# A recommendation model on one core: a third PSUM bank for transposed rows, and one engine for the pair copies

## The edit

`ROW_BANKS` is 3: units of transposed rows go round three banks. The bank for that comes from the top: `top1_ps` and `top2_ps` become two parts of one bank, and the dense part of layer 1 waits for the last round's sigmoid in place of its first relu. In groups 0 to 6 ScalarE makes all 16 copies of each half group, VectorE none; in the last group both still share them. The spare products of the last group change: two each ahead of chunks 7 and 10 come in (128 columns each), two of 256 columns go, and ahead of the very last layer 1 there is one of 256 columns where there were two.

```diff
@@ -39,6 +39,7 @@
 PART = -(-SPARSE // SPLIT)
 PAIR_ROWS = SLOT * SPLIT
 
+ROW_BANKS = 3
 BATCH_QUADS = 8
 BANK_QUADS = 4
 BATCHES = GROUP // QUAD // BATCH_QUADS
@@ -127,9 +128,10 @@
         def ps(name, banks):
             return ctx.enter_context(nc.psum_tensor(name, [P, banks * BANK], fp32))
 
-        rows_T = [ps(f"rows_T{i}", 1) for i in range(2)]
+        rows_T = [ps(f"rows_T{i}", 1) for i in range(ROW_BANKS)]
         products = [ps(f"products{h}", BATCH_QUADS // BANK_QUADS) for h in range(BATCHES)]
-        top1_ps, top2_ps = ps("top1_ps", 1), ps("top2_ps", 1)
+        top_ps = ps("top_ps", 1)
+        top1_ps, top2_ps = top_ps[:, 0:TURN], top_ps[:, TURN:BANK]
 
         first_raw = sb("first_raw", [P, 2], i32)
         first_wrap, first_in = sb("first_wrap", [P, 1], i32), sb("first_in", [P, 1], i32)
@@ -283,22 +285,15 @@
                     b += group * GROUP
                     ins = nc.vector.tensor_copy(
                         fields[:, b:b + n, 1 + f:1 + f + nf],
-                        rows_T[v % 2][:, col:col + n * nf].rearrange("p (n f) -> p n f", f=nf))
+                        rows_T[v % ROW_BANKS][:, col:col + n * nf].rearrange("p (n f) -> p n f", f=nf))
                 ins.then_inc(fields_ready, 1)
-
-            def pairs_in(group, h):
-
-                dve.wait_ge(multiplied, BATCHES * group + h + 1)
-                take_pairs(nc.vector.tensor_copy, group, h, PLACES[:8]).then_inc(taken_dve[h], 1)
 
             fields_in(0, 0)
             for group in range(LAST):
                 fields_in(group, 1)
                 fields_in(group, 2)
-                pairs_in(group, 0)
                 fields_in(group, 3)
                 fields_in(group + 1, 0)
-                pairs_in(group, 1)
             fields_in(LAST, 1)
             fields_in(LAST, 2)
             dve.wait_ge(multiplied, BATCHES * LAST + 1)
@@ -327,7 +322,7 @@
             def pairs_in(group, h):
 
                 act.wait_ge(multiplied, BATCHES * group + h + 1)
-                take_pairs(nc.scalar.copy, group, h, PLACES[8:]).then_inc(taken_act[h], 1)
+                take_pairs(nc.scalar.copy, group, h, PLACES).then_inc(taken_act[h], 1)
 
             def relu1(i):
 
@@ -404,13 +399,15 @@
 
                 c0, c1 = units_of(group)[u]
                 v = unit_number(group, u)
-                if v >= 2 and first == 0:
-                    pe.wait_ge(fields_ready, v - 1)
+                if v >= ROW_BANKS and first == 0:
+                    pe.wait_ge(fields_ready, v - ROW_BANKS + 1)
                 for k in range(c0 + first, min(c0 + first + blocks, c1)):
                     c = group * GROUP_CHUNKS + k
-                    block_T = rows_T[v % 2][:, (k - c0) * P:(k - c0 + 1) * P]
+                    block_T = rows_T[v % ROW_BANKS][:, (k - c0) * P:(k - c0 + 1) * P]
                     if k > c0 and (group in BUSY_GROUPS or (group == LAST and u == 0)):
                         keep_busy(block_T, 1)
+                    if group == LAST and k in (7, 10):
+                        keep_busy(block_T, 2)
                     pe.wait_ge(gathered[c], 16)
                     ins = nc.tensor.transpose(block_T, rows[:, c, :], w[:, IDENT:IDENT + P])
                     if k == c1 - 1:
@@ -424,7 +421,6 @@
                 for q in range(q0, quads_after(units[u][1])):
                     h, at = divmod(q, BATCH_QUADS)
                     if at == 0 and group > 0:
-                        pe.wait_ge(taken_dve[h], group)
                         pe.wait_ge(taken_act[h], group)
                     n = QUAD * SPARSE
                     col = at // BANK_QUADS * BANK + at % BANK_QUADS * n
@@ -451,7 +447,7 @@
 
                 lo, hi = HEADS[i]
                 if i > 0:
-                    pe.wait_ge(top1_ready, i)
+                    pe.wait_ge(probs_ready, i)
                 nc.tensor.matmul(top1_ps[:, 0:hi - lo], w[:, TW1X:TW1X + T1],
                                  fields[:, lo:hi, 0], start=True, stop=False)
 
@@ -462,7 +458,8 @@
                 if g0 == 0:
                     for h in range(BATCHES):
                         more = hi == BATCH and h == 1
-                        pe.wait_ge(taken_dve[h], hi // GROUP)
+                        if hi == BATCH:
+                            pe.wait_ge(taken_dve[h], 1)
                         pe.wait_ge(taken_act[h], hi // GROUP + 3 * more)
                 for g in range(g0, g1):
                     ins = nc.tensor.matmul(top1_ps[:, 0:hi - lo], wp[:, g, :], pairs[:, g, at:at + hi - lo],
@@ -523,28 +520,23 @@
             multiply(LAST, 1)
             layer2(ROUNDS - 1)
             transposes(LAST, 2)
-            pe.wait_ge(taken_dve[1], LAST)
             pe.wait_ge(taken_act[1], LAST)
-            spare = top1_ps[:, 0:BANK]
-            pe.wait_ge(top1_ready, ROUNDS)
-            keep_busy(spare, 1, WIDE)
             multiply_late(2, 1, 0, 6)
             transposes(LAST, 3, 0, 1)
             multiply_late(2, 1, 6)
             layer3(ROUNDS - 1)
             transposes(LAST, 3, 1, 1)
-            keep_busy(spare, 1, WIDE)
             multiply_late(3, 1, 0, 5)
             transposes(LAST, 4)
             multiply_late(3, 1, 5)
-            pe.wait_ge(taken_dve[0], GROUPS)
+            pe.wait_ge(taken_dve[0], 1)
             pe.wait_ge(taken_act[0], GROUPS)
             multiply_late(4, 1)
             transposes(LAST, 5)
             layer1_dense(ROUNDS)
             multiply_late(5, 2)
-            pe.wait_ge(probs_ready, ROUNDS)
-            keep_busy(top2_ps, 2, WIDE)
+            pe.wait_ge(taken_act[1], LAST + 1)
+            keep_busy(products[1], 1, WIDE)
             layer1(ROUNDS)
             layer2(ROUNDS)
             layer3(ROUNDS)
```

## The computation

```python
h = relu(dense_x @ bw1 + bb1)                      # 13 -> 256
x_bottom = relu(h @ bw2 + bb2)                     # 256 -> 128
sparse_embs = emb_tables[field_idx, sparse_x]      # 26 rows of 128 per sample
combined = concatenate([x_bottom[:, None, :], sparse_embs], axis=1)
interactions = einsum('bfd,bgd->bfg', combined, combined)
x_int = interactions[:, rows, cols]                # 27 * 26 / 2 = 351
x_final = concatenate([x_bottom, x_int], axis=-1)
t = relu(x_final @ tw1 + tb1)                      # -> 128
t = relu(t @ tw2 + tb2)                            # -> 64
return sigmoid(t @ tw3 + tb3)                      # -> 1
```

## The kernel as it stood

| | |
|---|---|
| time, median of 3 (lowest, highest) | 148.04 us (145.25, 152.03) |
| the profiled execution's own time | 145.91 us |
| its span | 144.1 us |
| TensorE, VectorE, ScalarE, GpSimd busy | 106.6, 56.2, 41.1, 98.5 us |
| granted TensorE clock, mean | 0.786 |
| GpSimd issues the last gather at | 132.32 us of the span |
| the last copies from `products` to `pairs` end at | 138.76 us of the span |
| gather, issue to landing (median) | 2.5 us |

### Its profile

The page is one execution under the profiler, slowest core; times in us unless marked ns, Lnnn a source line. Parts: engine busy times, 40 slices in busy tenths (PEclk is TensorE's granted clock), DMA queues, the critical chain, the costliest instruction groups (busy, mean ns, idle before and its releaser), DMA issues.

```text
span 144.1 us, 1768 instructions
## 1 busy us (share of the span) xinstructions
PE 106.6 (74%) x594; PEld 83.8 (58%) x594; DVE 56.2 (39%) x221; ACT 41.1 (29%) x156; POOL 98.5 (68%) x108
## 2 busy tenths in 40 slices
PE   2996594774785966776889985774975986789892
PEld 1345382563684854555668953553864854787671
DVE  1813062261617162261707162261617162264520
ACT  4311040040505061040505062040505061046632
POOL 0877777777777777777777777777777777777000
PEclk9999959555579999655555999555579999689999
DMA  3622111222221112222222112122112112222000
GB/s 51 224 55 52 50 43 55 55 59 55 57 55 52 51 47 55 55 59 55 55 55 53 42 50 55 55 55 59 55 52 52 46 52 59 55 55 55 18 0 1
DMA packets 3940, 7.78 MB, mean 54 GB/s; under 512 B 1998, under 2 KB 1998, under 8 KB 3932
## 3 DMA queue, kind: packets, MB, share of 16 engines
q0 software_dynamic: 3328, 6.82, 18.3%
q1 hardware_dynamic: 578, 0.82, 1.9%
q10 hardware_dynamic: 26, 0.04, 0.1%
HBM read 7.67 MB, written 0.00 MB: 53 GB/s over the span
## 4 chain that ended last, share of the span: by engine, by line
POOL 58%; issue 20%; PE 9%; DMA 6%; DVE 4%; ACT 1%; SPq 0%
POOL rows L241 58%; DMA rows<-table,row_index 4%; PE top_ps L468 2%; DVE pairs L188 2%; PE products L432 2%; PE rows_T L415 2%; DMA raw<-index_base 2%; PE products L445 1%; DVE fields L284 1%; PE top_ps L400 1%; PE top_ps L479 0%; PE top_ps L486 0%; DVE wrapped L256 0%; DVE row_index L259 0%; SPq L220 0%
## 5 line engine op out<-in xcount | busy, mean ns | idle before, releaser
L241 POOL DMA_INDIRECT rows<-table,row_index x103 | 97.2, 944 | 31.4 <-issue 30.8
L415 PE MATMUL rows_T<-w,rows 128*128 128x128 f32 x104 | 37.8, 373 | 30.1 <-DMA rows<-table,row_index 29.8
L188 ACT COPY pairs<-products 32x56 f32<-32x56 f32 x120 | 29.1, 243 | 72.0 <-PE products L432 66.2
L284 DVE COPY fields<-rows_T 128x494 f32<-128x494 f32 (+9 forms) x86 | 22.6, 313 | 65.1 <-PE rows_T L415 64.6
L432 PE MATMUL products<-fields 128*128 128x104 f32 x240 | 44.9, 351 | 0.0
L432 PEld LDWEIGHTS products<-fields 128*128 128x128 f32 x240 | 43.3, 270 | 1.3 <-issue 1.2
L415 PEld LDWEIGHTS rows_T<-w,rows 128*128 128x128 f32 x104 | 18.2, 177 | 43.8 <-DMA rows<-table,row_index 40.2
L188 DVE COPY pairs<-products 32x56 f32<-32x56 f32 x120 | 28.9, 241 | 13.0 <-PE products L432 11.3
L400 PE MATMUL rows_T<-w 128*128 128x128 f32 x78 | 18.1, 322 | 0.0
L400 PEld LDWEIGHTS rows_T<-w 128*128 128x128 f32 x78 | 15.8, 250 | 0.6 <-issue 0.6
L468 PE MATMUL top_ps<-pairs,wp 128*128 128x128 f32 (+1 forms) x70 | 9.3, 275 | 0.4 <-DVE pairs L188 0.4
(11 more groups left out here) (26 smaller groups left out, 23.0 us busy)
## 6 DMA issues: line engine op xcount, KB each, us to landing
rows<-table,row_index POOLq DMA_INDIRECT x103, 2.5
wp<-pair_weights SPq DMA_DIRECT2D x1, 448.0 KB, 3.8
w<-weights SPq DMA_DIRECT2D x1, 291.5 KB, 3.2
raw<-index_base SPq DMA_DIRECT2D x1, 58.5 KB, 2.3
db<-dense_bw ACTq DMA_DIRECT2D x1, 39.0 KB
first_raw<-first_index_base SPq DMA_DIRECT2D x1, 1.0 KB, 2.1
rows<-table,first_index POOLq DMA_INDIRECT x1, 2.7
out<-probs SPq DMA_DIRECT2D x1, 2.0 KB
```

What stands on the lines that cost most here:

```text
L188: last = copy(dst[SLOT * j:SLOT * (j + 1), h, s, 0:g1 - g0], src[SLOT * s:SLOT * (s + 1), s, g0:g1])
L241: nc.gpsimd.indirect_dma_start(rows[:, c, :], None, table, bass.IndirectOffsetOnAxis(row_index[:, group, k:k + 1], 0)).then_inc(gathered[c ...
L284: ins = nc.vector.tensor_copy(fields[:, b:b + n, 1 + f:1 + f + nf], rows_T[v % 2][:, col:col + n * nf].rearrange("p (n f) -> p n f", f=nf))
L415: ins = nc.tensor.transpose(block_T, rows[:, c, :], w[:, IDENT:IDENT + P])
```

## Forecast, written ahead of the run

The prediction took GpSimd's 103 gathers to bound the kernel, with only the tail able to move. Its terms, +2.0 + 0.4 - 0.3 = +2.1 us and some of the clock term, led from 148.04 to 150.2 us, range 146.5 to 152.8.

## Measured

New time over old: 1.0648, so slower.

| | before | after |
|---|---|---|
| time, median of 10 runs each | 145.70 us | 154.71 us |
| ratio, 95% interval | | 1.0648 (1.0603 to 1.0693) |
| the profiled execution's own time | 145.91 us | 154.88 us |
| its span | 144.1 us | 152.5 us |
| VectorE, ScalarE busy | 56.2, 41.1 us | 29.1, 67.7 us |

A forecast was written before the change was run, and what follows sets the result against it.

The forecast's parts named there:

- the wait: Tail, last full group: ScalarE alone needs 4.08 us for 16 copies, so the top's first layer starts at about 130.2: +2.0 us.
- where gathers set the pace: Groups 1 to 6: TensorE waits for gathers, so a third bank and a freer VectorE bring nothing to the end.
- the clock term: Behind the wait before 130.2: 20 to 30 products at 66 ns more, +1.5 us; given a third, so +0.5 us.
- the small terms: Tail: four new spare products on the chain, +0.4 us; one wide spare less ahead of the last layer 1, -0.3 us.
- the other side: Tail: clock stays higher, products of 3.33 us shrink to 2.3, freed VectorE saves another microsecond: 145 us; faster by over 2%, 0.08.

## Looking back

### Why the prediction was wrong: the wait was sized rightly, the clock behind it was not

**The main cause.** The change took 154.71 us against 145.70. It moves 8 of the 16 copies of a half group from VectorE to ScalarE. For the last full half group ScalarE then ends at 129.82 us where both ended at 127.93; TensorE stands without work for 2.46 us ahead of layer 1 of the last full round (the first top layer of the last group but one), and behind that the granted clock is at 1.2 GHz, where it was at 2.4 GHz before. This lower clock is the largest part of the loss. With 12 spare products (matmuls whose result nobody uses) put into that wait of the changed kernel, the clock behind it stayed at 2.4 GHz until about 141 us and the kernel took 151.05 us. The copies alone, with nothing else of the change, took 153.94 us against 145.23 by the median (three of four runs at 154 to 155, one at 149.84); with 12 spare products in the wait they took 148.23 against 145.68.

**The parts, from the traces.** The store of the result is issued at 150.90 us where it was at 142.54, 8.36 us later. Layer 1's late start is 1.78 us of this. From layer 1 to the store it is 20.93 us, against 14.35 before. The changed kernel with its copies shared as before, whose trace has the clock at 2.4 GHz there, took 15.40 us for the same instructions. So 1.05 us is what the new order of the spare products costs, and 5.53 us is the lower clock. These are differences of single executions, and so estimates. The two kernels with the copies alone agree: 20.28 us at the lower clock, 14.35 with the 12 spares in the wait and the clock high.

**Right: nothing is to be had where gathers set the pace.** The prediction said that a freer VectorE and a third bank bring nothing in groups 1 to 6. VectorE's busy time fell from 56.2 to 29.1 us, and the last gather was issued at 132.28 us, 132.32 before.

**Right: the wait.** It forecast 16 copies in 4.08 us and layer 1 at 130.2 us, 2.0 us late. Measured: 4.00 us, 129.97 us, 1.78 us late.

**Wrong: the clock term.** The prediction gave a lower clock behind the wait a third of a chance and 1.5 us: "20 to 30 products at 66 ns more". The chance was too low: all ten runs of the changed kernel took 153.99 us or more, its profile shows the fall, and with the copies alone three runs of four were at 153.8 to 155.0 us. The price was too low in both factors. The 208 ns of a `products` instruction, from which the 66 ns come, were read where the clock was low for part of the time only (0.50, then 0.78); with it low throughout, 8 of them took 1.98 us, 248 ns each, which is 105 more than at the higher clock (1.14 us). And the clock was low for most of TensorE's work to the end, from about 130 to 137 us and from 140 us on: some 90 recorded instructions and not 20 to 30. The last layer 1 took 3.22 us (1.75 before). Measured, the term was 5.5 us.

The Trainium skill, "TensorE: Matmul & The Clock Gate", section "What's actually happening", says that "the default state is throttled, and activity releases the throttle." The traces agree behind the wait: granted 0.97 in the 2 us in which TensorE had next to no work, 0.50 in the 6 us behind it, and 1.00 there once 12 spare products filled the wait. They do not show it for the second fall, at 140 us, ahead of which TensorE was busy for 1.80 of 2 us.

**Wrong: the small terms.** The prediction put +0.4 us for four more spares and -0.3 us for one fewer at the end, +0.1 together. At the higher clock the traces show 1.05 us and nothing. Two of the new spares take 0.71 us, not 0.4. They stand ahead of the transposes for which VectorE's copy waits, where the old ones of 256 columns, which the prediction left out of its sum, stood behind them and filled TensorE's wait for that copy. The one fewer at the end gives nothing back, as the last layer 1 then waits 0.39 us for the last copies. In the timed runs the new banks and spares without the moved copies gave a ratio of 1.0075 (0.9997 to 1.0152), which 1.05 us fits. The banks took no part: with them and the old spares the stretch from layer 1 to the last `products` is 9.21 us, as before.

**A second fall of the clock is not explained.** With VectorE helping again for that one half group the kernel took 148.70 us, ratio 1.0236. The wait and the first low stretch were gone, yet the clock was at 0.53 on average from 136 us on. The changed kernel with 12 spares in the wait shows it too (151.05 us), and so does one run of it with the old spares put back (149.17 us). The first of these kernels and the one with all copies shared have the same work behind layer 1, for 8.2 us with the same pieces at the same distances, and only one of the two traces shows the fall. So neither the spares nor the banks decide it alone, and what does stays open. From layer 1 to the store it costs 1.9 to 2.4 us, by the traces with this fall alone against those without a fall (17.72 and 17.29 against 15.40 us with the new spares, 16.72 against 14.35 with the old).

**The base.** The prediction started from 148.04 us, the median of three runs; ten runs gave 145.70. Its own terms, +2.1 and +0.5 for the clock, make 2.6 us, of which it took 2.2, or 1.5%. Its upper end of 152.8 us was 4.8 us above its base, and the measured loss is 9.0 us: it lies beyond the range by the size of the loss, not by the base. The faster kernel that it named as the other side, 145 us with the clock high through the tail, did not come in any run.

### What to carry to other kernels

Where TensorE has only one late engine to wait for, a new wait of 2 us on the chain that ends the kernel has two prices: itself, and the matmul work behind it if the clock falls. Price the second as the whole of the work to the end, not as a few instructions, and give it the better half of the chances if the same trace already shows a fall after a shorter gap (here after 1.60 us). Take that price from rows at the lower clock throughout. Balance moved work by the latest deadline: giving back 8 of the 112 moved copies gave back 4.1 of the 6.5 points. Where the wait can't be removed, fill it: 24 matmul instructions of no use took the changed kernel from 154.71 to 151.05 us. And put such instructions behind the work that another engine waits for, not ahead of it: that order alone was 1.05 us here.

### What the runs showed of the hardware

- ScalarE's copies of 32x56 from PSUM took the same time alone as beside VectorE: 16 in 4.00 us (250 ns each) and 8 in 2.04 us (255 ns each). Reading PSUM side by side with VectorE cost ScalarE nothing here. The Trainium skill, "VectorE: DVE Perf Modes", section "The TRN2 errata — SBUF-src ops pay a fixed extra latency per instruction", has 172 cycles and one per element at 1.2 GHz for a ScalarE copy from PSUM, an estimate of 190 ns. The traces don't agree: they have 250 ns from start to start, and that is what counts here.
- The same code runs its tail in different times from run to run: the kernel with the copies alone gave 149.84 and 153.83 to 154.98 us.
- A gap ahead of the tail, in which TensorE waits for a gather, was followed by the lower clock in five of the eight traces (1.36, 1.60, 1.61, 1.76 and 1.88 us without work) and not in the other three (1.42, 1.49 and 1.77 us). The length of the gap alone does not decide it.
- The 12 spare products (24 matmul instructions of fp32) took 2.84 us at the higher clock, 237 ns a product; the estimate of 2.0 us was low.
